# Half the heads of a group at a time, parts of weights split in place, and keys times values as fp32 products

## The edit

It has these parts. (1) Octets become "sextets": 6 heads, one half of one group, so 40 slots of 384 columns in place of 30 of 512; the four sextets of the first half of the heads come before the four of the second. (2) The ten steps run in the same order by halves: five tiles for the first six heads, then five for the last six, so the first half's sums are complete at step 4, and the pipeline of slots starts at step 1 in place of step 5. (3) `Wk`, `Wv`, `Wf` and `Wo` are split in place: the high part is the upper half of each fp32 word, read with a step of two bf16 elements, and the low part is written over the lower half; the instructions that wrote high copies are gone. (4) All chunks of `Wf` are loaded as the tokenizer's buffers come free, without a ring; GpSimd makes the low parts of chunks 0 to 16 and of the even ones behind, VectorE of the odd ones from 17 on (before: from 11 on). (5) The 12 duos of folds are spread over the steps as 2, 2, 2, 1, 1, 0, 2, 2. (6) Keys times values: one fp32 product per head and step in place of three bf16 ones; ScalarE still writes the fp32 key features, VectorE copies the values to SBUF as fp32, and no low parts of either are made. (7) The products that only kept TensorE busy, 16 at the start and 5 in each of slots 1 and 2, are gone; those of the experts stay. (8) The tokenizer's pieces and loads are reordered: three pieces share one tile of coordinates before the next tile is needed.

```diff
 TILE_ORDER = (TEXT_TILE, 0, 1, 2, 3)
+HALF_HEADS = HEADS // 2
+PAIR_ORDER = tuple(g * HALF_HEADS + half * HALF_HEADS // 2 + n
+                   for half, g, n in itertools.product(range(2), range(G), range(HALF_HEADS // 2)))
...
+def halves(words):
+    names = "abcd"[:len(words.shape) - 1]
+    pairs = words.bitcast(BF16).rearrange(f"p {' '.join(names[:-1])} ({names[-1]} two) -> p {' '.join(names)} two", two=2)
+    return (pairs[:, :, :, 1], pairs[:, :, :, 0])
...
     SLOTS = 2 * GROUPS
     STEPS = ((0, 0), (1, 0), (0, 1), (1, 1), (0, 2), (1, 2))
-    PIECES = tuple((*step, c) for step, c in itertools.product(STEPS, range(CUTS)))
+    PIECES = tuple((u, i, c) for (u, c), i in itertools.product(STEPS, range(PAIRS)))
     FEATS, LOWS, WEIGHTS = 3, 2, 3
...
+    EARLY = 8
+    def bank(self, d):
+        return self.ps[:, 2 + d % 2 if d < self.EARLY else 7 - d % 2]
     def source(self, d):
-        return self.ps[:, d % 2, :].rearrange("p (u k c) -> p k u c", u=2, k=2)
+        return self.bank(d).rearrange("p (u k c) -> p k u c", u=2, k=2)
     def place(self, part, d):
-        return part[:, :, 2 * d * P:2 * (d + 1) * P].rearrange("p k (u c) -> p k u c", u=2)
+        first, second = PAIR_ORDER[2 * d:2 * d + 2]
+        return part.rearrange("p k (u c) -> p k u c", c=P)[:, :, first:second + 1:second - first]
...
     RING = 2
-    def __init__(self, nc, a, fixed, weights, arena, kv_f, rows, ps_p, ps_kv, sem):
-        self.nc, self.a, self.kv_f, self.rows, self.ps_p, self.ps_kv = nc, a, kv_f, rows, ps_p, ps_kv
+    def __init__(self, nc, a, fixed, weights, arena, rows, ps_p, ps_kv, sem):
+        self.nc, self.a, self.rows, self.ps_p, self.ps_kv = nc, a, rows, ps_p, ps_kv
         self.hi, self.lo = fixed.take(HEADS, KVW, dt=BF16), fixed.take(HEADS, KVW, dt=BF16)
-        self.w_hi, self.w_lo = weights.take(2, 2 * INNER, dt=BF16), weights.take(2, 2 * INNER, dt=BF16)
+        self.kv_f = weights.take(2, 2 * INNER)
+        self.w_hi, self.w_lo = halves(self.kv_f)
         self.kf = arena.take(self.RING, self.HH, 2, DH)
-        self.kf_hi = self.kf.bitcast(BF16)[:, :, :, :, 1::2]
-        self.kf_lo = arena.take(self.RING, self.HH, 2, DH, dt=BF16)
-        self.v_hi, self.v_lo = (arena.take(self.RING, self.HH, KVW, dt=BF16) for _ in range(2))
-        self.w_in, self.w_hi_done, self.w_lo_done, self.ones_set = (sem("kv_" + n) for n in ("w_in", "w_hi", "w_lo", "ones"))
+        self.v = arena.take(self.RING, self.HH, KVW)
+        self.w_in, self.w_lo_done, self.ones_set = (sem("kv_" + n) for n in ("w_in", "w_lo", "ones"))
         self.projected = (sem("k_projected"), sem("v_projected"))
-        self.kf_ready, self.kf_lo_ready, self.v_hi_ready, self.v_lo_ready = (sem(n) for n in (
-            "kf_ready", "kf_lo_ready", "v_hi_ready", "v_lo_ready"))
+        self.kf_ready, self.v_ready = sem("kf_ready"), sem("v_ready")
         self.summed, self.hi_ready, self.lo_ready = sem("kv_summed"), sem("kv_hi_ready"), sem("kv_lo_ready")
...
     def project(self, pe, s, kv):
-        t, hf = TILE_ORDER[s // 2], s % 2
+        hf, n = divmod(s, TILES)
+        t = TILE_ORDER[n]
         if s == 0:
             pe.wait_ge(self.w_lo_done, 4)
-        pe.wait_ge(self.rows.lo, s // 2 + 1)
+        if hf == 0:
+            pe.wait_ge(self.rows.lo, n + 1)
         if s:
-            pe.wait_ge(self.v_lo_ready if kv else self.kf_ready, s)
+            pe.wait_ge(self.v_ready if kv else self.kf_ready, s)
         mm, xt = self.nc.tensor.matmul, self.rows.xt
         cols = slice(kv * INNER + hf * self.HC, kv * INNER + (hf + 1) * self.HC)
...
     def accumulate(self, pe, s):
-        hf, m = s % 2, s % self.RING
+        (hf, n), m = divmod(s, TILES), s % self.RING
         if s == 0:
             pe.wait_ge(self.rows.lo, self.rows.LOTS[1][1])
-        for ready in (self.kf_lo_ready, self.v_hi_ready, self.v_lo_ready):
+        for ready in (self.kf_ready, self.v_ready):
             pe.wait_ge(ready, s + 1)
         for j in range(self.HH):
-            for n, (k, v) in enumerate(((self.kf_hi, self.v_hi), (self.kf_hi, self.v_lo), (self.kf_lo, self.v_hi))):
-                last = self.nc.tensor.matmul(self.ps_kv[:, hf, j * KVW:(j + 1) * KVW],
-                                             k[:, m, j].rearrange("p s d -> p (s d)"), v[:, m, j, :],
-                                             start=s < 2 and j == 0 and n == 0,
-                                             stop=s >= self.STEPS - 2 and j == self.HH - 1 and n == 2, skip_group_check=True)
+            last = self.nc.tensor.matmul(self.ps_kv[hf][:, j * KVW:(j + 1) * KVW],
+                                         self.kf[:, m, j].rearrange("p s d -> p (s d)"), self.v[:, m, j, :],
+                                         start=n == 0 and j == 0, stop=n == TILES - 1 and j == self.HH - 1,
...
-    def high_weights(self, act, n):
-        k, cols = self.quarter(n)
-        act.wait_ge(self.w_in, 16)
-        self.nc.scalar.activation(self.w_hi[:, k, cols], self.kv_f[:, k, cols], ACT.Copy).then_inc(self.w_hi_done, 1)
...
-            act.wait_ge(self.ones_set, 2)
-        if s >= self.RING:
-            act.wait_ge(self.summed, s - self.RING + 1)
-        self.nc.scalar.activation(self.v_hi[:, m, :, 0:DH], self.of_heads(1), ACT.Copy).then_inc(self.v_hi_ready, 1)
     def of_half(self, hf):
-        return self.ps_kv[:, hf, 0:self.HH * KVW].rearrange("p (h d) -> p h d", h=self.HH)
+        return self.ps_kv[hf][:, 0:self.HH * KVW].rearrange("p (h d) -> p h d", h=self.HH)
...
+        dve.wait_ge(self.w_in, 16)
         self.nc.vector.tensor_tensor(self.w_lo[:, k, cols], self.kv_f[:, k, cols], self.w_hi[:, k, cols],
                                      ALU.subtract).then_inc(self.w_lo_done, 1)
     def ones(self, dve):
-        for part, value in ((self.v_hi, 1.0), (self.v_lo, 0.0)):
-            self.nc.vector.memset(part[:, :, :, DH:KVW], value).then_inc(self.ones_set, 1)
-    def low_features(self, dve, s):
+        self.nc.vector.memset(self.v[:, :, :, DH:KVW], 1.0).then_inc(self.ones_set, 1)
+    def values(self, dve, s):
         m = s % self.RING
-        dve.wait_ge(self.kf_ready, s + 1)
+        dve.wait_ge(self.projected[1], s + 1)
+        if s == 0:
+            dve.wait_ge(self.ones_set, 1)
         if s >= self.RING:
             dve.wait_ge(self.summed, s - self.RING + 1)
-        self.nc.vector.tensor_tensor(self.kf_lo[:, m], self.kf[:, m], self.kf_hi[:, m], ALU.subtract).then_inc(self.kf_lo_ready, 1)
-    def low_values(self, dve, s):
-        m = s % self.RING
-        dve.wait_ge(self.v_hi_ready, s + 1)
-        if s >= self.RING:
-            dve.wait_ge(self.summed, s - self.RING + 1)
-        self.nc.vector.tensor_tensor(self.v_lo[:, m, :, 0:DH], self.of_heads(1), self.v_hi[:, m, :, 0:DH],
-                                     ALU.subtract).then_inc(self.v_lo_ready, 1)
+        self.nc.vector.tensor_copy(self.v[:, m, :, 0:DH], self.of_heads(1)).then_inc(self.v_ready, 1)
     def store_low(self, dve, hf):
         heads = slice(hf * self.HH, (hf + 1) * self.HH)
...
     def __init__(self, nc, a, arena, tokenizer, sem):
         self.nc, self.a, self.tokenizer = nc, a, tokenizer
-        self.staged = arena.take(self.RING, INNER)
-        self.wf_hi, self.wf_lo = (arena.take(self.WF, INNER, dt=BF16) for _ in range(2))
-        self.wo_hi, self.wo_lo = (arena.take(INNER // P, DIM, dt=BF16) for _ in range(2))
...
-            sp.wait_ge(self.tokenizer.w_lo_ready, len(self.tokenizer.SPLIT))
-        for c in chunks:
-            source, ring, _, _ = self.parts(c)
-            if c >= self.RING:
-                self.wait_low(sp, c - self.RING)
-            sp.dma_start(ring, source).then_inc(self.arrived[c % self.RING], 16)
+        return self.wo[:, chunks, :], self.wo_hi[:, chunks, :], self.wo_lo[:, chunks, :]
+    def lot(self, c):
+        return next(n for n, chunks in enumerate(self.LOTS) if min(c, self.WF) in chunks)
+    def wait_in(self, eng, c):
+        eng.wait_ge(self.arrived[self.lot(c)], 16 * len(self.LOTS[self.lot(c)]))
+    def load_chunks(self, sp, *places):
+        for c in places:
+            sp.dma_start(self.wf[:, c, :], self.a['wf'][PAIR_ORDER[c]]).then_inc(self.arrived[self.lot(c)], 16)
+    def load(self, sp):
+        tok = self.tokenizer
+        sp.wait_ge(tok.reduced, tok.PAIRS)
+        self.load_chunks(sp, 0)
+        sp.wait_ge(tok.reduced, 2 * tok.PAIRS)
+        sp.wait_ge(tok.hi_used, 6)
+        sp.wait_ge(tok.lo_used, tok.lows_before(6))
+        self.load_chunks(sp, 1, 15, 16, 17)
+        sp.wait_ge(tok.reduced, 3 * tok.PAIRS)
+        self.load_chunks(sp, 2)
+        sp.wait_ge(tok.hi_used, 10)
+        sp.wait_ge(tok.lo_used, tok.lows_before(10))
+        self.load_chunks(sp, 18)
+        sp.wait_ge(tok.hi_used, 12)
+        sp.wait_ge(tok.lo_used, tok.lows_before(12))
+        sp.wait_ge(tok.reduced, 4 * tok.PAIRS)
+        self.load_chunks(sp, 3, 12, 19, 20)
+        sp.wait_ge(tok.w_lo_ready, len(tok.SPLIT))
```

(209 more changed lines are left out.)

167 lines of the change are left out of this document (72 added, 95 removed).

## The program it belongs to

```python
def layer(x, txt, ...):                       # per core: x 3x512x192, txt 128x192
    xb = 2.0 * pi * x[..., None] * freq_bands              # 6 bands
    h = concat([einsum(concat([sin(xb), cos(xb)]), W), txt])   # 640 tokens x 192
    x = layernorm(h)
    k, v = heads(x @ Wk), heads(x @ Wv)                    # 12 heads of 64
    q = gelu(heads(x @ Wq[g]) @ Wt[g] + bt[g])             # 4 groups g
    q = layernorm(q) * gt[g] + betat[g]
    qf = concat([relu(q), relu(-q)]) / sqrt(128)
    kf = concat([relu(k), relu(-k)])
    kv = einsum('hnd,hnm->hdm', kf, v)                     # keys times values
    out = einsum('ghnd,hdm->ghnm', qf, kv)
    out = out / (einsum('ghnd,hd->ghn', qf, kf.sum(n)) + 1e-6)
    h = h + gelu(layernorm(out @ Wf + bf)) @ Wo + bo       # Wf: 3072 x 768
    return h + soft_experts(layernorm(h))                  # 8 experts, 4 slots each
```

## Baseline

| | before |
|---|---|
| median of 3 runs | 370.56 us (370.47 to 371.37) |
| the profiled execution | 370.11 us; span of its slowest core 368.4 us |
| spans of the 8 cores | 362.3 to 368.4 us, granted clock 0.958 to 0.980 |
| busy, us: PE, DVE, ACT, POOL | 333.4, 283.2, 271.2, 185.4 |

### Its profile

One profiled execution on the slowest core, in us unless ns is written; L12 is line 12 of the kernel. 1 busy time (PEld: TensorE's weight loads), 2 busy tenths in 40 slices (PEclk: granted clock), 3 DMA queues, 4 the chain that ended last, 5 costly groups with the idle time before them and its releaser, 6 DMA issues.

```text
span 368.4 us, 7474 instructions; the slowest of 8 cores (362.3 to 368.4 us)
## 1 busy us (share of the span) xinstructions
PE 333.4 (91%) x2831; PEld 239.3 (65%) x2831; DVE 283.2 (77%) x507; ACT 271.2 (74%) x439; POOL 185.4 (50%) x180
## 2 busy tenths in 40 slices
PE   6899988998898775989799999999999998989986
PEld 6886776676676453656456666666766675655864
DVE  1689989979998969999996868777797668635432
ACT  2978789958856799798768997899789986821440
POOL 4000100014878559999976676775667567601000
PEclk9699999999999989899989999999999999999895
DMA  7999936001635004684322121311212233330001
GB/s 192 309 336 259 293 108 173 0 2 43 169 91 172 3 0 117 152 178 118 61 46 43 34 55 30 58 30 34 54 30 50 38 46 44 57 60 0 3 0 53
DMA packets 40836, 32.61 MB, mean 89 GB/s; under 512 B 33824, under 2 KB 35040, under 8 KB 40544
## 3 DMA queue, kind: packets, MB, share of 16 engines
q1 hardware_dynamic: 40800, 32.14, 35.3%
HBM read 23.77 MB, written 0.49 MB: 66 GB/s over the span
## 4 chain that ended last, share of the span: by engine, by line
PE 46%; DVE 23%; issue 12%; ACT 9%; DMA 6%; POOL 3%; SPq 1%; POOLq 0%; DVEq 0%; ACTq 0%
PE banks L824 25%; DVE large L208 3%; DMA large<-in_tok_w 3%; DMA sources<-sources 3%; PE banks L236 3%; PE banks L786 2%; DVE large L187 2%; ACT sources L907 2%; POOL large L651 2%; DVE large L640 2%; DVE sources L956 2%; DVE sources L951 1%; DVE sources L992 1%; DVE sources L970 1%; ACT large L172 1%
## 5 line engine op out<-in xcount | busy, mean ns | idle before, releaser
L824 PE MATMUL banks<-large,sources 128*128 128x384 bf16 x720 | 125.3, 332 | 6.9 <-DMA sources<-sources 3.4
L907 ACT ACTIVATE sources<-banks,fixed 64x512 f32<-64x512 f32 (+1 forms) x160 | 106.7, 667 | 17.9 <-PE banks L786 15.6
L824 PEld LDWEIGHTS banks<-large,sources 128*128 128x128 bf16 x720 | 69.8, 99 | 53.0 <-DMA sources<-sources 6.7
L1081 POOL TENSOR_TENSOR sources<-sources 128x512 bf16<-128x512 f32 x60 | 67.7, 1133 | 35.4 <-ACT sources L907 35.1
L236 PE MATMUL banks<-large 128*128 128x384 bf16 (+1 forms) x288 | 52.7, 340 | 6.8 <-ACT large L166 6.7
L1074 POOL TENSOR_TENSOR sources<-sources,fixed 128x8 f32<-128x8 f32 x30 | 53.5, 1783 | 2.3
L236 PEld LDWEIGHTS banks<-large 128*128 128x128 bf16 (+1 forms) x288 | 39.9, 154 | 17.5 <-issue 8.3
L651 POOL TENSOR_TENSOR large<-large 128x768 bf16<-128x768 f32 (+1 forms) x18 | 35.5, 1980 | 11.9 <-DVE large L640 7.6
L964 DVE TENSOR_REDUCE sources<-sources 128x8 f32<-128x512 f32 x30 | 20.5, 682 | 25.8 <-ACT sources L894 25.7
L302 POOL TENSOR_TENSOR fixed<-fixed 128x2 f32<-128x2 f32 (+1 forms) x3 | 1.3, 425 | 73.5 <-DVE fixed L317 73.5
L992 DVE TENSOR_TENSOR sources<-sources 128x512 bf16<-128x512 f32 x30 | 24.9, 828 | 8.8 <-ACT sources L917 8.8
(11 more groups left out here) (178 smaller groups left out, 681.9 us busy)
## 6 DMA issues: line engine op xcount, KB each, us to landing
large<-in_wf SPq DMA_DIRECT2D x24, 384.0 KB, 3.6
large<-in_tok_w SPq DMA_DIRECT2D x9, 576.0 KB, 10.8
sources<-in_wq_t SPq DMA_DIRECT2D x1, 3072.0 KB, 16.6
large<-in_x SPq DMA_DIRECT2D x6, 384.0 KB, 11.1
sources<-in_kv_w SPq DMA_DIRECT2D x1, 1536.0 KB, 15.3
large<-in_wo SPq DMA_DIRECT2D x2, 288.0 KB, 3.3
sources<-sources SPq DMA_TRANSPOSE x30, 3.1
fixed<-in_bf SPq DMA_DIRECT2D x1, 384.0 KB, 12.8
```

Source lines behind the costliest of these rows:

```text
L824: last = self.nc.tensor.matmul(self.ps_y[:, half, 0:self.HC], lhs, rhs[:, c, half * self.HC:(half + 1) * self.HC], start=c == 0 and n == 0 ...
L907: last = self.nc.scalar.activation(self.phi[sign * DH:(sign + 1) * DH, k % 2, lo:hi, head, :], self.ps_t[rows, k % 2, lo * P:hi * P].rearr ...
L1081: self.nc.gpsimd.tensor_tensor(self.phi_lo[:, k % 2, :, head], self.phi[:, k % 2, :, head], self.phi_hi[:, k % 2, :, head], ALU.subtract). ...
```

## Measured

Change in run time: -1.3%.

| | before | after |
|---|---|---|
| median, us (4 runs each, one chip) | 370.97 (370.47 to 371.67) | 366.81 (365.7 to 367.38) |
| ratio | 1 | 0.9874, 95% interval 0.984 to 0.9908 |
| profiled execution; span of its slowest core | 370.11; 368.4 | 367.07; 365.4 |
| spans of the 8 cores; granted clock | 362.3 to 368.4; 0.958 to 0.980 | 359.8 to 365.4; 0.957 to 0.970 |

A forecast was written before the change was run, and what follows sets the result against it. TensorE was taken as the bound behind 200 us, with 19.0 us open between 75 and 200 us, where VectorE was busier. Sum: 370.6 - 12 - 4 + 7 - 1 - 3 = 357.6 us; predicted 357.5, range 347 to 368.

The forecast's parts named there:

- Behind 200 us the sextets give TensorE the same products, so no gain: Behind 200 us: TensorE is the bound, busy 123.28 of 125 us; same products in smaller lots, no gain expected.
- TensorE's idle time from 19 to 7 us, minus 12: Between 75 and 200 us: less VectorE work and slots starting four steps earlier cut TensorE's idle time, minus 12 us.
- The idle products, minus 4: Between 75 and 200 us: products that only kept TensorE busy, 3.8 us, go; minus 4 us.
- The fp32 products, plus 7: Keys times values: 60 fp32 products, 12 to 16 us in all, replace 180 bf16 ones of 7.2 us; plus 7.
- The tokenizer, minus 1: Tokenizer, first 75 us: 2 us gained from earlier weights, about as much lost by a cold start; minus 1 in sum.
- The cold start: Tokenizer: a cold start was to lose about the 2 us that earlier weights may gain.
- A better clock, minus 3: Whole kernel: a granted clock somewhat better than 0.96, minus 3 us.
- The strongest rival: Pipeline of slots: busy ScalarE and shorter slots open 0.5 us waits in 40 slots, giving 377 us; slower had 0.09.

## Review

### Why the direction was right and the size was not

The prediction was 357.5 us (its sum gives 357.6), 13 us less than before; measured were 366.8, 4.2 us less. The time lay in its range, the direction held, and two thirds of the gain were missing.

**The main cause of the outcome.** The change does what it was forecast to do between 75 and 200 us: as means of the eight cores, TensorE's idle time there fell from 19.6 to 7.6 us, 12 us, and the fp32 products of keys times values took 7.7 us more than the bf16 ones. The queries' early start is worth 5.0 us: a kernel with the slots put back to start four steps later took that much more on the median core with the usual clock, and so as much as the kernel before. The rest of the forecast gain went into products that became longer. Over the whole kernel TensorE's idle time fell by 11.7 us and its busy time rose by 8.5 us: the fp32 products added 7.7, the tokenizer's products at a lower clock 5.3, the products with `Wf` 4.5, and the idle products took 9.3 less. On the slowest core alone it was 8.5 us less idle and 5.5 us more busy, which gives the 3 us between the profiled spans.

**"Behind 200 us the sextets give TensorE the same products, so no gain": the step that failed.** No gain was right, no loss was not: each tile of slots took 40.3 us in place of 38.9, and of the 10.6 us by which the first tile was ahead, 4.4 were left at the end (a part of the 10.6 is only the mark, as less of the next tile was done by then). The number of products is the same, but their operand is now every second bf16 element of fp32 words. From start to start a 384-column product takes 170.1 ns in place of 162.5, so 720 of them cost 5.5 us, most of it where TensorE has no idle time. With the same words read contiguously they took 162.5 ns again. The kernel then stood 8.0 us below the kernel before on the median core of its chip, against 5.0 us for the kernel after on another chip, so of the 5.5 us about 3 reached the time of the kernel. With contiguous reads a tile still took 40.0 us against 38.9 before and 40.3 after, because the shorter slots now made TensorE wait for the DMA that turns the outputs (1.9 us in 100). I had looked at what in-place splitting takes from the other engines and not at how TensorE reads the result.

The Trainium skill, "SBUF — State Buffer", in the section on the DMA port swizzle, says that a step of up to eight bf16 elements is free. The measurement differs: a step of two cost 4.7% here, and the measurement decides.

**The step from the tokenizer to keys and values, which the prediction put at nothing.** The first product of keys times values came 11.5 us behind the tokenizer's end, in place of 7.2. One part of that is the early loads of `Wf`: they let GpSimd work without a pause just where VectorE normalizes, and its four normalizations took 4.79 us (before, four like them took 2.44 us on core 0). With the loads of `Wf` put behind the tokenizer they took 1.8 to 2.5 us, the step 9.1 us, and the median core stood 8.1 us below the kernel before on the same chip, against 5.0 for the kernel after on another: again about 3 us. No run has both late loads and contiguous reads, so whether the two add up is not shown.

**TensorE's idle time from 19 to 7 us, minus 12: right.** 7.75 us were measured on the slowest core. With the slots started late it was 9.7 to 11.3 us, so the head start made about 3 of the 12 us and the other parts the rest.

**The idle products, minus 4: right for the ten in the stretch of keys and values**, which no longer stand in TensorE's busy time. The sixteen at the start cost nothing: with the tokenizer's pieces in the old order, the loads of `Wf` behind it and no idle products it ended at 78.7 us, with them before at 78.6.

**The fp32 products, plus 7: right as a term, and incomplete as a trade.** They take 7.4 us more of TensorE at clock 1.00 (14.6 against 7.2), 9.1 on the slowest core, whose clock was lower there. But with three bf16 products put back, VectorE has 10.9 us more to do from 75 to 200 us, TensorE is idle for 14.6 us, and the kernel takes 368.9 us, 2 us more than the kernel after (ratios to before 0.9958 and 0.9874, whose intervals do not overlap). The fp32 form is the better one here, because it loads the engine that had open time and relieves the one that set the pace.

**The tokenizer, minus 1: right by luck.** It ended 0.2 us earlier. The new order is worth 2.4 us (its end at 76.3 against 78.7 us), but the profiled execution gave 2 us of it back: the granted clock was 0.87 to 0.89 from 25 to 75 us where it had been 1.00, and the tokenizer ended at 78.4 us. The cold start that I had feared did not come: in the first 25 us the clock was 0.95 to 0.97, against 0.86 to 0.93 before. Why the clock was lower later stays open; the same kernel had cores at 1.00 there in another execution. The Trainium skill, "TensorE: Matmul & The Clock Gate", section "Seeing it yourself", describes a limit on peak current that sets a die to 13/16 of the clock when three or more of its cores run dense products. Such stretches at 0.81 do occur here. But in one execution of the kernel after two cores of a die stood at 0.81 from 25 to 75 us and the other two at 1.00, and from 200 to 300 us TensorE was busy without a gap at 1.00 on all eight cores, which that rule alone does not explain.

**A better clock, minus 3: wrong for the kernel as a whole.** It did come between 75 and 200 us on the median core, 0.985 in place of 0.965, but not on the slowest core (0.95 and 0.96), and the tokenizer's lower clock took it back: over the whole span the eight cores had 0.958 to 0.980 before and 0.957 to 0.970 after. The stage of keys and values still begins with a pause of TensorE, behind which the clock goes down to 1.2 GHz for 3.4 to 6.8 us on five of the eight cores. With the loads of `Wf` behind the tokenizer it stayed at 2.4 GHz there on all eight.

**The strongest rival was shorter slots that open waits of 0.5 us each.** It did not come in the kernel after: between 180 and 320 us TensorE waited for 1.8 us in all. It lay just behind: with contiguous reads, and so shorter products, TensorE waited for 3.4 to 4.5 us in the same stretch.

### What to carry to other kernels

Splitting fp32 weights in place saves copies on the other engines and space, but puts a price on every product that reads them; count those products where TensorE is the bound. Splitting out of place there, if another engine has time, would avoid it; that was not tried here. Weights that arrive earlier also start work earlier on the engine that splits them, and it can slow a neighbour just where the critical path passes. When a change relieves the engine that sets the pace, ask for each stage what TensorE's products will cost in their new form, not only how many there are. A dearer product can still be the right one: compare it with what its replacement needs from the busiest engine, as fp32 against three bf16 products showed.

### What the runs showed of the hardware that was not expected

- A moving operand of 384 bf16 columns with a step of two elements: 170.1 ns from start to start; contiguous: 162.5 ns. A product of fp32 with 65 columns and 128 rows: 243 ns of busy time at clock 1.00 (14.6 us over 60), against 120 ns (7.2 us over 60) for the three bf16 products in its place.
- VectorE's four fp32 normalizations from SBUF to SBUF took 4.79 us beside GpSimd at work without a pause, and 2.23 us with GpSimd working for part of them. This fits what the Trainium skill, "SBUF — State Buffer", section "SBUF: two separate sides", says of a port pair that VectorE in its faster modes and GpSimd hold in turn; no run here separated the port from other reasons.
- The granted clock of one and the same tokenizer was 0.87 (core 2 of the first profiled execution, 25 to 75 us) or 1.00 (core 1 of a later one), and TensorE was busy for 50.00 or 46.26 of the 50 us. A TensorE that is full at a lower clock need not be the cause of its own slowness.
